# Query weights loaded in quarters, table rows written from SyncE's queue

## The edit

The loads of uq_a and ukT are cut into quarters and that of qr_a into halves, each with its own semaphore. SyncE, not ScalarE, writes the two table blocks, at fixed places between its loads: the first after uq_b, the second after the first half of qr_a. The last quarters and the second half of qr_a wait for the first gathered windows. Each load of w_o comes ahead of a spreading step, not behind it. The second rounding of the rope remainder moves from head 2 to head 8 (VectorE: from 3 to 9), and the checks and roundings of the feed-forward chunks move to other heads. New semaphores are left out below.

```diff
@@ -65,8 +65,8 @@
 TURNS = ((0, 5), (5, WIN))
 UNITS = 2 * len(TURNS)
 
-CHECKS = {0: (0, 1), 2: (2,), 4: (3, 4), 6: (5,), 8: (6, 7), 10: (8,), 12: (9, 10), 14: ()}
-ROUNDS = {1: (0,), 3: (1, 2), 5: (3,), 7: (4, 5), 9: (6,), 11: (7, 8), 13: (9,), 15: (10,)}
+CHECKS = {0: (0,), 2: (1,), 4: (2,), 6: (3, 4), 8: (5,), 10: (6, 7), 12: (8, 9), 14: (10,)}
+ROUNDS = {1: (0,), 3: (1,), 5: (2,), 7: (3,), 9: (4, 5), 11: (6,), 13: (7, 8), 15: (9, 10)}
 
 LEAD = 3
 
...
@@ -341,14 +342,21 @@
                                 sp.dma_start(kvg[(t0 - g * GQ) * WIN:(t1 - g * GQ) * WIN, g, :],
                                              wins[q][t0 - q * LQ:t1 - q * LQ, :, 0:KVC]).then_inc(gath[s], 16)
 
-                def load_half(w, name, i, done):
-
-                    hs = slice(i * H // 2, (i + 1) * H // 2)
+                def load_heads(w, name, i, done):
+
+                    hs = slice(i * H // len(done), (i + 1) * H // len(done))
                     sp.dma_start(w[:, hs, :], a[name][:, hs, :]).then_inc(done[i], 16)
 
                 def load_context(s, half):
                     cs = slice(half * KC // 2, (half + 1) * KC // 2)
                     sp.dma_start(ctxs[s][:, cs, :], a["ctxT"][s][:, cs, :]).then_inc(ctx_in[s][half], 16)
+
+                def write_table(s):
+                    sp.wait_ge(tab_lat, s + 1)
+                    sp.wait_ge(tab_rope, s + 1)
+                    rows = slice(FRONT + s * BLOCK, FRONT + s * BLOCK + TROWS)
+                    sp.dma_start(table[rows, :].rearrange("(p t) c -> p (t c)", p=P),
+                                  tab[s][:, :, :].rearrange("p t c -> p (t c)")).then_inc(tab_out[s], 16)
 
                 load(wkv[:, 0:KVC // R, :], "wkvc", wkv_in)
                 for half in range(2):
@@ -359,20 +367,27 @@
                 for half in range(2):
                     load_context(1, half)
                 load(uq_b[:, :, :], "uq_b", uq_b_in)
-                load_half(uq_a, "uq_a", 0, uq_in)
-                load_half(ukT, "ukT", 0, uk_in)
+                write_table(0)
+                for i in range(2):
+                    load_heads(uq_a, "uq_a", i, uq_in)
+                    load_heads(ukT, "ukT", i, uk_in)
                 load(qr_b[:, :, :], "qr_b", qr_b_in)
-                load(qr_a[:, :, :], "qr_a", qr_in)
-                load_half(uq_a, "uq_a", 1, uq_in)
-                load_half(ukT, "ukT", 1, uk_in)
+                load_heads(qr_a, "qr_a", 0, qr_in)
+                write_table(1)
+                load_heads(uq_a, "uq_a", 2, uq_in)
+                load_heads(ukT, "ukT", 2, uk_in)
                 sp.wait_ge(fill_ok, 4)
                 load(q_rope[R:R + GQ].rearrange("p t h -> p (t h)"), "other_query", far_in)
                 load(k_rope[R:R + GQ].rearrange("p j t -> p (j t)"), "far_query", far_in)
+                sp.wait_ge(win_in[0], 16)
+                load_heads(uq_a, "uq_a", 3, uq_in)
+                load_heads(ukT, "ukT", 3, uk_in)
+                load_heads(qr_a, "qr_a", 1, qr_in)
 
                 for s in range(STEPS):
-                    spread(s)
                     hs = slice(wo_heads(s)[0], wo_heads(s)[-1] + 1)
                     sp.dma_start(wo[:, hs, :], a["wo"][:, hs, :]).then_inc(wo_in[s], 16)
+                    spread(s)
                 load(uv[:, :, :], "uv", uv_in)
                 load(down_s[:, :], "down_s", ds_in)
 
@@ -540,9 +555,9 @@
                     pe.matmul(bank(LATENT_BANKS[h % 2]), ukT[:, h, :], qn[h % 2][:, :], start=True, stop=True).then_inc(l_mm, 1)
 
                 def rope(i):
-                    if i == 0:
-                        pe.wait_ge(qr_in, 16)
-                        pe.wait_ge(qr_lo, 2)
+                    if i % (H // 4) == 0:
+                        pe.wait_ge(qr_in[i // (H // 4)], 16)
+                        pe.wait_ge(qr_lo, i // (H // 4) + 1)
                     if i >= 2:
                         pe.wait_ge(r_act, i - 1)
                         pe.wait_ge(r_dve, i - 1)
@@ -740,15 +755,15 @@
                 pe.wait_ge(qc2_lo, 1)
                 pe.wait_ge(mean_ok, 1)
                 for h in range(H):
-                    if h % (H // 2) == 0:
-                        pe.wait_ge(uq_in[2 * h // H], 16)
+                    if h % (H // UQ_PARTS) == 0:
+                        pe.wait_ge(uq_in[h // (H // UQ_PARTS)], 16)
                     if h == 0:
                         pe.wait_ge(uq_lo, 1)
                     elif h % (H // UQ_PARTS) == 0:
                         pe.wait_ge(uq_low, h // (H // UQ_PARTS))
                     nope(h)
-                    if h % (H // 2) == 1:
-                        pe.wait_ge(uk_in[2 * h // H], 16)
+                    if h % (H // UQ_PARTS) == 1:
+                        pe.wait_ge(uk_in[h // (H // UQ_PARTS)], 16)
 
                     if h in (1, ROPE_LAG):
                         pe.wait_ge(tab_lat, 1 if h == 1 else SEQS)
@@ -854,13 +869,6 @@
                         (k_rope[0:R] if part else k_lat)[:, j0:j0 + n, s * LQ:(s + 1) * LQ],
                         ps[0:R if part else P, b, 0:n * LQ].rearrange("p (j t) -> p j t", j=n), ACT.Copy).then_inc(key_ok, 1)
 
-                def write_table(s):
-                    act.wait_ge(tab_lat, s + 1)
-                    act.wait_ge(tab_rope, s + 1)
-                    rows = slice(FRONT + s * BLOCK, FRONT + s * BLOCK + TROWS)
-                    act.dma_start(table[rows, :].rearrange("(p t) c -> p (t c)", p=P),
-                                  tab[s][:, :, :].rearrange("p t c -> p (t c)")).then_inc(tab_out[s], 16)
-
                 def write_mean(s):
 
                     act.wait_ge(mean_mm, s + 1)
@@ -914,7 +922,6 @@
                 take_norm((5, 6))
                 act.wait_ge(means_ok, 1)
                 write_mean(0)
-                write_table(0)
                 act.wait_ge(qc_mm, 2)
                 act.activation(qc2[:, 0, :], ps[:, 7, 256:256 + TOK], ACT.Copy).then_inc(qc2_hi, 1)
                 act.activation(qc[:, :], ps[:, 7, 0:TOK], ACT.Copy).then_inc(qc_act, 1)
@@ -922,14 +929,13 @@
                     high_rest(uq_2, uq_b, i, UQ_PARTS, uq_b_in, uq_hi)
                 take_table(1)
                 write_mean(1)
-                write_table(1)
                 for h in range(H):
                     if h >= ROPE_LAG and h % 2:
                         take_rope((h - ROPE_LAG) // 2)
                     if h >= 1:
                         take_latent(h - 1)
-                    if h in (1, 2):
-                        high_rest(qr_2, qr_b, h - 1, 2, qr_b_in, qr_hi)
+                    if h in (1, H // 2):
+                        high_rest(qr_2, qr_b, h // (H // 2), 2, qr_b_in, qr_hi)
                     if h in UNIT_HEADS:
                         take_keys(*divmod(UNIT_HEADS.index(h), UNITS))
                 for i in range((H - ROPE_LAG + 1) // 2, H // 2):
@@ -1187,8 +1193,8 @@
                     if h == 0:
                         rope_products(1)
                         rope_sum(1)
-                    if h in (2, 3):
-                        low_rest(qr_2, qr_b, h - 2, 2, qr_hi, qr_lo)
+                    if h in (2, H // 2 + 1):
+                        low_rest(qr_2, qr_b, h // (H // 2), 2, qr_hi, qr_lo)
                     if h >= ROPE_LAG and h % 2:
                         take_rope((h - ROPE_LAG) // 2)
                 for i in range((H - ROPE_LAG + 1) // 2, H // 2):
```

More of the change, by code:

```diff
@@ L240, in build @@
         ffn_raw, ffn_hi = ([tiles[f"ffn_{kind}{c}"] for c in range(IC)] for kind in ("raw", "hi"))
[L243 to L246, removed]
+        c_in, kr_in, wkv_in, x_in, dq_in, seg_in, far_in, uv_in, ds_in, uq_b_in, qr_b_in = sems(
+            "c_in kr_in wkv_in x_in dq_in seg_in far_in uv_in ds_in uq_b_in qr_b_in")
+        uq_in = [sem(f"uq_in{i}") for i in range(UQ_PARTS)]
+        uk_in = [sem(f"uk_in{i}") for i in range(UQ_PARTS)]
+        qr_in = [sem(f"qr_in{i}") for i in range(2)]
         slow_in = [sem(f"slow_in{c}") for c in range(IC)]
```

## What the kernel has to compute

```python
kv_c = kv @ W_kvc                      # kv: 361 context rows a sequence, W_kvc: 512 x 128
q_c = q @ W_dq                         # q = layernorm(x): 100 rows a sequence, W_dq: 512 x 192
q_nope = (q_c @ W_uq)                  # 16 heads x 128
q_rope = _rope(q_c @ W_qr)             # 16 heads x 64
k_nope = (kv_c @ W_uk); v = (kv_c @ W_uv)
k_rope = _rope(kv_c @ W_kr)
scores = (einsum(q_nope, k_nope) + einsum(q_rope, k_rope)) * scale
good = (k_ids <= qs) & (k_ids >= qs - LOOKBACK)   # LOOKBACK = 8
attn = softmax(where(good, scores, NEG))
x = x + einsum(attn, v) @ W_o
g = einsum('th,ih->ti', layernorm(x), gate_w) * gate_s      # INTER = 1408
u = einsum('th,ih->ti', layernorm(x), up_w) * up_s
x = x + einsum('ti,hi->th', silu(g) * u, down_w) * down_s
```

## Where the time went without the edit

| | |
|---|---|
| median of 3 runs | 139.54 us (138.91 to 139.63) |
| profiled execution | 138.52 us, span of its slowest core 136.6 us |
| TensorE busy | 124.1 us, 91% of the span |
| VectorE, ScalarE, GpSimd busy | 78.3, 61.1, 24.0 us |
| memory read, over the span | 22.51 MB, 172 GB/s with what is written |
| SyncE's queue | 21.44 MB, 52.0% of 16 DMA engines |
| chain that ended last | PE 41%, DMA 28%, SyncE's queue 18% |

### Its profile

The page is one execution under the profiler, slowest core; times in us unless marked ns, Lnnn a source line. Parts: engine busy times, 40 slices in busy tenths (PEclk is TensorE's granted clock), DMA queues, the critical chain, the costliest instruction groups (busy, mean ns, idle before and its releaser), DMA issues.

```text
span 136.6 us, 2215 instructions; the slowest of 8 cores (132.7 to 136.6 us)
## 1 busy us (share of the span) xinstructions
PE 124.1 (91%) x781; PEld 114.7 (84%) x781; DVE 78.3 (57%) x191; ACT 61.1 (45%) x124; POOL 24.0 (18%) x31
## 2 busy tenths in 40 slices
PE   6999996779969997999999999999999999999940
PEld 6999994769859987999889998999988989898810
DVE  0045834396435517768743546354586897868772
ACT  3013171466547730232648586788216543333300
POOL 8903137032799000000000000000011000000000
PEclk9999999999999999999999999999999999999996
DMA  4999989977747866669999999991000000000004
GB/s 96 255 305 287 277 148 343 257 202 247 213 97 257 254 158 200 254 209 281 281 297 327 332 349 335 338 407 66 0 2 2 0 5 0 0 0 0 0 5 125
DMA packets 7976, 24.62 MB, mean 180 GB/s; under 512 B 1034, under 2 KB 3060, under 8 KB 7700
## 3 DMA queue, kind: packets, MB, share of 16 engines
q1 hardware_dynamic: 6970, 21.44, 52.0%
q0 software_dynamic: 288, 1.55, 3.9%
q10 hardware_dynamic: 706, 1.46, 3.4%
HBM read 22.51 MB, written 1.02 MB: 172 GB/s over the span
## 4 chain that ended last, share of the span: by engine, by line
PE 41%; DMA 28%; SPq 18%; issue 4%; DVE 4%; ACT 1%; POOLq 1%; POOL 0%; ACTq 0%; DVEq 0%
DMA ffn_raw<-ffn_w_dram 14%; SPq L341 14%; PE ps L679 12%; PE ps L636 10%; DMA kv_table<-tab 9%; PE ps L694 7%; PE ps L490 5%; DMA windows<-kv_table,idx 5%; SPq L332 3%; PE ps L474 3%; PE ps L628 2%; SPq L375 2%; DVE x_rows L1244 1%; DVE scaled L1241 1%; PE ps L498 1%
## 5 line engine op out<-in xcount | busy, mean ns | idle before, releaser
L636 PE MATMUL ps<-out_head,w_o 128*128 128x200 f32 x128 | 24.3, 335 | 0.3 <-ACT out_head L894 0.3
L636 PEld LDWEIGHTS ps<-out_head,w_o 128*128 128x128 f32 x128 | 21.7, 190 | 1.3 <-ACT out_head L894 0.7
L838 ACT ACTIVATE low_halves<-ffn_raw 128x1536 bf16<-128x1536 uint16 x11 | 16.3, 1483 | 5.2 <-DMA ffn_raw<-ffn_w_dram 5.1
L679 PE MATMUL ps<-x_normT,ffn_hi 128*128 128x400 f32 (+1 forms) x96 | 17.9, 334 | 0.0
L679 PEld LDWEIGHTS ps<-x_normT,ffn_hi 128*128 128x128 f32 x96 | 16.4, 189 | 0.8
L1016 DVE TENSOR_REDUCE q_nope<-ps 128x200 f32<-128x400 f32 x16 | 9.2, 574 | 11.0 <-PE ps L533 11.0
L1028 DVE CAST ffn_hi<-ffn_raw 128x1536 fp32r<-128x1536 f32 x11 | 10.5, 957 | 6.6 <-ACT low_halves L838 6.5
L409 POOL TENSOR_TENSOR ln_rstd<-ln_var,ln_power 100x1 f32<-100x1 f32 x4 | 2.3, 581 | 62.0 <-DVE ln_var L986 62.0
L694 PE MATMUL ps<-ffn_hi,hidden_parts 128*100 128x512 f32 x44 | 11.7, 394 | 0.0
L847 ACT ACTIVATE q_lat<-ps 128x200 f32<-128x200 f32 x16 | 8.2, 514 | 6.8 <-PE ps L540 6.8
L581 PE MATMUL ps<-key_latT,q_lat 128*128 128x99 f32 x50 | 9.7, 274 | 0.3 <-ACT q_lat L847 0.3
(11 more groups left out here) (127 smaller groups left out, 214.7 us busy)
## 6 DMA issues: line engine op xcount, KB each, us to landing
ffn_raw<-ffn_w_dram SPq DMA_DIRECT2D x11, 768.0 KB, 20.1
w_o<-wo_dram SPq DMA_DIRECT2D x4, 768.0 KB, 4.5
windows_ctx<-ctxT_dram SPq DMA_DIRECT2D x4, 384.0 KB, 9.8
w_uq_a<-uq_a_dram SPq DMA_DIRECT2D x2, 512.0 KB, 17.8
w_ukT<-ukT_dram SPq DMA_DIRECT2D x2, 512.0 KB, 19.7
w_o<-wo_dram SPq DMA_DIRECT2D x1, 1024.0 KB, 7.2
w_uv<-uv_dram SPq DMA_DIRECT2D x1, 1024.0 KB, 11.3
gathered<-windows SPq DMA_DIRECT2D x24, 36.0 KB
```

The costliest lines, as they stand in the source:

```text
L636: last = pe.matmul(bank(4 + m), wo[:, h, m * P:(m + 1) * P], oh[h % 2][:, :], start=(h == 0), stop=(h == H - 1), skip_group_check=True)
L679: last = pe.matmul(ps[:, which * LEAD + c % LEAD, 2 * LQ * seqs.start:2 * LQ * seqs.stop], wt[:, at:at + P], rounded_or(exact, x1T[:, k, s ...
L838: act.activation(halves[:, :], low_halves(c), ACT.Copy, accum_out=low_mass[:, c:c + 1]).then_inc(checked, 1)
```

## Measured

Run time went up by 2.8%.

The changed kernel takes 146.78 us (median of four executions, 142.53 to 157.31), the kernel before 139.52. The ratio is 1.0285, 95% interval 1.0171 to 1.0398: slower by about 2.9%, where faster by 1.5% was forecast.

What follows compares the result with a forecast made beforehand. TensorE was taken to set the pace almost everywhere. Closing waits of 2.46 us, perhaps some tenths from spread roundings, less 0.5 for a cast, gave net about 2.1 of 139.54 us: 137.4 us forecast, range 135.8 to 139.5.

Steps and rivals of the forecast that it cites:

- The long thread in front is a queue, not work.: Before the feed-forward loads: first table write, issued at 14.99 us, lands 12.79 us later behind weight loads issued before it.
- The first write lands near 20 us, the gather is issued at 23.4.: First table write, only loads up to uq_b ahead, lands near 20 us; GpSimd's rest work, ending at 23.4, sets the gather.
- The first windows land near 30 us instead of 34.9.: Window gather, 6.19 us long before: with GpSimd's rest work setting its start, first windows land near 30 us, not 34.9.
- The way to the other side: Gather among landing weights takes 12.79 us; last quarters late, spreading and feed-forward loads about 4 us later; near 142; slower 0.14.
- 2.46 us of waits close.: TensorE waits shrink or go: 0.70 before first query product, 0.41 before first key-weight product, 1.35 for rotated keys.
- One more cast ahead of the output copy, 0.5 us.: Rounding chunks 9 and 10 after the last head adds a 0.95 us VectorE cast before its output copy; 0.5 counted against.
- The feed-forward loads start 2 us earlier.: SyncE issues three weight loads, about 2 us, before the spreading; feed-forward loads, at 58.31 us before, start about 2 us earlier.

## Review

### Why the prediction was wrong

The main cause of the 2.9%: SyncE's waits for the table blocks stop the weight loads that stand behind them, and the transfer engines run short. From 15 to 24 us they were busy 0.58 to 0.70 of the time, mean of the cores, against 0.94 to 1.03 before, and 1.03 MB fewer had been moved by 24 us. That megabyte is then moved beside the gathers, and TensorE waits 3.37 us in the mean for query weights, where it waited 0.14. Two measurements show it. With the table writes given back to ScalarE and no weight load held any more, and every other part of the change kept, the engines were busy 0.93 to 1.07 in that stretch, no core waited for weights, and the kernel took 139.23 and 140.50 us beside 138.57 to 139.94 for the kernel before. With only the two writes moved to SyncE in the kernel before, the wait for weights was there, 4.16 us in the mean, and it took 141.54 and 142.05 us beside 139.49 to 141.01. By the mean span of the eight cores, one profiled execution each, the kernel before took 134.8 us, the changed one 139.5, the one with only the two writes moved 137.9, and the one with no weights held 136.2: the waits account for most of the 4.7 us, and 1.4 us stays without them.

Point by point:

- *"The long thread in front is a queue, not work."* The prediction took the 12.79 us of the first table write for time that could be skipped at no cost. This is the step that failed. What the write waited for was weights being moved by engines that were nearly always busy. Taking them out from ahead of the write doesn't remove them; it puts them behind it. The sum counted the gaps that would close and gave no price to the time in which SyncE issues nothing. The Trainium skill, page "DMA: Bandwidth & Descriptors", section "Anatomy of one DMA — SWDGE (gpsimd) path", says that DMA engines do not wait on semaphores: a wait stands on the issuing sequencer, and the engines just consume their queues. The trace agrees: the share was 0.26 on core 7 from 15 to 18 us, when its queue had run out.
- *The first write lands near 20 us, the gather is issued at 23.4.* Right in kind: the gathers were issued at 23.1 to 26.8 us, on every core just behind GpSimd's own work and not behind the write, and a second write of the same size landed within 2.6 us of its issue on core 0.
- *The first windows land near 30 us instead of 34.9.* Wrong: 31.3 to 39.1, later than before in the mean (35.1 against 33.2). There was less to gain than the slowest core showed: only two cores issued the gather as late as 28.7 and 29.0 us before, the other six at 24.4 to 26.0, and the mean moved by 1.4 us. And the gather was priced at 6.19 us by the row of one core (5.8 to 8.3 over all), read while the engines were 0.70 busy in the mean (28 to 32 us; 1.01 in the changed kernel). There it took 9.8 to 13.3 us on the six cores where the third quarters were issued 0.4 to 0.7 us behind it, and 6.4 and 6.7 on the two where they came 1.4 us and more behind it; on these two the second gather took over 12 us instead. With the gather held until the third quarters had landed it took 5.2 to 7.3.
- *The way to the other side: a gather as slow as the first table write, then the last quarters, the spreading and the feed-forward loads late, 142 us.* "Slower" had a chance of 0.14. The slow gather came on six cores, and the feed-forward loads started 4.1 us later in the mean (61.1 against 57.0 us). But the time was lost on another path: TensorE stood for the third quarters, no core waited for the last ones, and the feed-forward loads, 14% of the chain that ended last before, are not on it after. That 142 us lies near the measured time is in part luck.
- *The clock.* Not in the sum. After its wait of 5.72 us core 0 worked at a granted clock of 0.50, the 1.2 GHz level of the two, and needed 5.93 us for work that then took 3.10. The mean over the cores was 0.72 and 0.78 in the two stretches from 36 to 44 us.
- *2.46 us of waits close.* The 1.35 us for rotated keys did, on all cores but one (0.27 left), but it was no gain: TensorE came there later, having waited elsewhere, and with no weights held these waits were 1.96 us in the mean, against 0.78 before. The 0.70 before the first query product and the 0.41 before the key weights were those of the slowest core alone; the other seven had neither before, and cores 1 and 4 got waits of 1.09 and 0.76 us at the first query product.
- *One more cast ahead of the output copy, 0.5 us.* It cost nothing that shows: VectorE's copy came 0.68 us behind ScalarE's, against 0.34 before, but the first residual sum came 1.5 us after ScalarE's first output copy (103.69 to 105.19 us), as before (97.94 to 99.43).
- *The feed-forward loads start 2 us earlier.* They started 7.9 us later on the slowest core (66.2 against 58.3 us), which hung on the windows. The head stage didn't suffer: with the moved checks ScalarE waited 0.3 us ahead of them in all, against 5.2, and about 1 us of the loss was won back behind the scores. What the moved checks did for that was not tried alone.

That the place of one load or another was at fault, the theory nearest to the cause, explains a part at most: with the third quarters put ahead of the second table write no core waited for them, but for windows and rotated keys, the scores started 2.0 us earlier in the mean of the cores, and the time was 141.95 and 143.63 us; with the gather held behind them it was slower by 3.3% (2.6 to 3.9), with a mean wait of 4.80 us for windows.

The changed kernel's profile also holds something that is not the change's. On cores 3 and 7 (7 is the slowest) TensorE waited 1.96 and 1.93 us for context rows, whose loads come first in both kernels, and then worked at a granted clock of 0.53 and 0.58 from 12 to 15 us. The first table products took 5.82 us there, against 4.06 on core 0, and the first table block was written 1.7 us and more after that of any other core. Whether the other executions had this is not known.

What stays open: why scores start 2.3 us later than before (49.5 against 47.2) when no weights are held and only quarters, w_o order and moved roundings remain, of which 0.5% of the time is seen. One difference that the trace shows, not tried alone: the last quarters of uq_a were issued at 14.0 to 16.1 us there, where the last halves had gone out at 8.5 to 9.6. Nor was the wait for the first windows, which holds the last quarters, tried alone.

### What to carry to other kernels

A wait in a queue that issues loads holds every load behind it; before putting one there, look at whether the transfer engines have work for as long as the wait lasts, by their share of busy time in that stretch. Where they are busy throughout, a short cut for one transfer is paid by another, so price the one that is displaced and not only the one that is brought forward. A duration read where the transfer engines had room is no price for it where they are full: the same gather took 5.2 to 7.3 us when it was held until the third quarters had landed, and up to 13.3 when they went out beside it.

### What the runs showed beyond that

- Table writes given to ScalarE's queue do not bypass SyncE's loads. The Trainium skill, "DMA: Bandwidth & Descriptors", section "Issuing engines are not separate DMA queues", says that transfers from all engines end on the same sixteen and interleave. The trace of the kernel before agrees: on its slowest core 288 KB from ScalarE's queue took 12.79 us behind SyncE's loads (5.6 to 11.1 on the other seven), where the same two writes took 2.3 and 2.9 us on core 0 of the changed kernel, each issued after a wait in SyncE's queue.
- Two waits are not the sum of one and one. With the first write alone in SyncE's queue the kernel was slower by 3.6% (2.5 to 4.7), with the second alone by 5.1% (4.0 to 6.2), with both 141.54 and 142.05 us beside 139.49 to 141.01, by the means 1.0%. Nor does the size of the shortfall set the loss: by 28 us a core was 0.8 MB behind with either alone, and 0.9 MB with both. That it is what the held loads then meet is not shown, and why the second alone is the worst was not settled.
- A load put ahead of a gather delays it even where nothing waits for that load: with the first 768 KB of w_o issued with the weights, the first windows landed at 35.0 to 41.0 us, and the kernel was 1.9% slower (1.0 to 2.8); with that load behind the wait for the windows they landed at 32.6 to 36.1 us.
